# Second cross attention of a gated layer stack: the weighing product taken over four row tiles (512 columns) instead of two (256), with half of the rows X kept in DRAM meanwhile

## The chip, the cores and the metric

The kernel runs on one core of one Trainium2 chip. The metric is the device time of one execution, in microseconds (us). A core has five engines that run their own instruction streams and meet at semaphores: PE (TensorE, matrix products into PSUM), DVE (VectorE), ACT (ScalarE), POOL (GpSimd) and SP, which here only issues DMAs.

## What is computed

Sixteen batches of 128 rows by 1024 columns go through four blocks in turn, each of which adds to x. The third one is what the change touches. Cut to what matters:

```python
x = x + tanh(g_xattn[0]) * L0_xattn(layernorm(x), ctx, ctx)
x = x + tanh(g_ffn[0])   * L0_ffn(layernorm(x))
x = x + tanh(g_xattn[1]) * L1_xattn(layernorm(x), ctx, ctx, ctx)
x = x + tanh(g_ffn[1])   * L1_ffn(layernorm(x))

def L1_xattn(q, k, c, s):            # per batch: 128 channels x 1024 positions
    qp = Wq @ instance_norm(q) + bq
    kp = Wk @ instance_norm(k) + bk
    sp = Ws @ s + bs
    attn = softmax(einsum('bcn,bcm->bnm', qp, kp), axis=-1)       # 1024 x 1024
    mean = einsum('bnm,bvm->bvn', attn, sp)
    mean_sq = einsum('bnm,bvm->bvn', attn, sp * sp)
    std = sqrt(relu(mean_sq - mean * mean))
    return instance_norm(c) * std + mean
```

Everything is float32; a product is made of three passes over a high and a low part of each operand (high·high, low·high, high·low).

## The kernel before

The program is `xattn0`, `ffn(0)`, `xattn1`, `ffn(1)`, one after the other; X, all sixteen batches, stays in SBUF throughout (64 KB of each partition). The third part, `xattn1`, takes from 790 to 1448 us of the profile.

**Steps.** A batch `b` of `xattn1` has 1024 query positions, that is eight tiles of 128. They are taken two at a time: a step `h` is one such pair, four steps a batch, `i = h % 4`. There are 64 steps, and three more ahead that only fill the pipeline. All engines walk the same list of steps, each with its own code order, written out by hand; there is no planner. Each engine takes its instructions strictly in that order, so an instruction that waits holds all behind it.

**The way of one pair h.** PE multiplies queries and keys into `work_ps` (`scores(h)`, 24 products of 512 columns, called at step h-3). DVE takes the row maximum (L1732), ACT the exponential (`exp`, L1648, x_p), DVE transposes within 32x32 blocks (`turn_blocks`, L1738) and inverts the row sums (L1742). SP then moves the blocks across partitions with four DMAs (`move`, L1406, x_pt_land). ACT rounds the landed tile to its high part (`head_scores`, L1655, x_pt_h, one instruction a tile), POOL subtracts to get the low part (`tail_scores`, L1481, x_pt_l). PE weighs the values: `weigh(h)`, L1544, 48 products of 256 columns; for each of 8 key tiles and for e = 0 (values) and e = 1 (their squares) three passes. Means and squares of a pair share one PSUM bank, and the two banks alternate with h. DVE divides both by the softmax sums (L1749, L1753; the sums reach all partitions through DRAM: `write_sums`, `spread_sums`, x_rcp_all) and adds the mean to X (L1760). ACT squares the mean (`square_mean`, L1661, x_ms), and POOL subtracts (`variance`, L1491, x_std).

**What else a batch has.** At i = 0, PE projects the queries (needs POOL's `tail_weights`, L1472, x_wk_l) and, between the halves of `weigh`, the keys of batch b+1; ACT and DVE turn them into high and low parts (`head_queries` L1634, `head_x` L1607, `head_keys` L1640, `tail_keys` L1719). At i = 1, PE projects the values, ACT takes the root of the variance. POOL makes low parts of values (`tail_values`, L1476) at i = 2 and i = 3.

**Semaphores that matter.** `pv_mm` counts finished `weigh` calls, `pt_head` and `pt_tail` tiles after ACT and POOL, `x_mean`, `mean2`, `sq_out`, `var` the four statistics stages. Before, `pt_land` and `pt_l` have three slots and `pt_h` two, each for one pair; `ms` and `rcp_all` have two.

**Order in a step h before.** ACT: `head_scores(h+1)` twice, `square_mean(h-1)`, then `exp(h+3)` twice. POOL: `tail_scores(h+1)` twice, other tails, then `variance` of earlier pairs. SP: `move(h+2)`, `spread_sums(h)`, `write_sums(h+3)`. `move(h+2)` waits until `weigh(h-1)` has read its slot.

Of the kernel before, what the change touches and what calls it, by code (L numbers as in the profile page):

```python
# [19 lines left out]
P = 128  # L20
ACT = mybir.ActivationFunctionType
ALU = mybir.AluOpType
# [35 lines left out]
def updated_stats(dve, env, b, S, mv):  # L58

    six, two = env["stats"][:], env["pair"][:, 0:2]  # L60

    wait(dve, S["x_new"], b + 1)
    dve.memset(env["pair"][:, 2:3], 0.0).then_inc(S["pair_clear"], 1)
    for h in range(2):
        dve.bn_stats(six[:, 6 * h:6 * h + 6], env["X"][:, b, 512 * h:512 * h + 512]).then_inc(S["row_stats"], 1)
# [4 lines left out]
    dve.scalar_tensor_tensor(mv[:, b, :], two, 1.0, two, ALU.mult, ALU.max).then_inc(S["row_kept"], 1)  # L70
# [883 lines left out]
class LastPair:  # L954
# [3 lines left out]
    def __init__(self, env, ms, std, rcp_all, spread):  # L958
        self.env, self.S, self.acc = env, env["attention_sems"], env["acc_ps"]
        self.NB, self.N = env["X"].shape[1:]  # L960
        self.h = 4 * self.NB - 1
        self.ms, self.std, self.rcp, self.spread = ms, std, rcp_all[:, self.h % 2], spread[self.h % 2]
        self.std_last, self.ctx_last = env["last_rows"]
        self.width = self.N // 4

    def products(self, dve):
        S, h, w = self.S, self.h, self.width
        means, squares = self.acc[:, h % 2, 0:w], self.acc[:, h % 2, w:2 * w]
        by_tile, by_row = (lambda ap: ap.rearrange("p (t n) -> p t n", t=2)), (lambda ap: ap.rearrange("p (n t) -> p t n", t=2))
        dve.wait_ge(S["pv_mm"], h + 1)  # L970
        dve.wait_ge(self.spread, 16 * (h // 2 + 1))
        dve.tensor_tensor(by_tile(means), by_tile(means), by_row(self.rcp), ALU.mult).then_inc(S["mean_out"], 1)
        dve.wait_ge(S["var"], h - 1)
        dve.tensor_tensor(by_tile(self.ms[:, h % 2, 1]), by_tile(squares), by_row(self.rcp), ALU.mult).then_inc(
            S["sq_out"], 1)
        dve.wait_ge(S["mean_out"], h + 1)
        x = self.env["X"][:, self.NB - 1, 3 * w:4 * w]
        dve.scalar_tensor_tensor(x, means, self.env["tg"][:, 5:6], x, ALU.mult, ALU.add).then_inc(S["x_mean"], 1)

    def square_mean(self, act):  # L980
        S, h, w = self.S, self.h, self.width
        act.wait_ge(S["x_mean"], h + 1)
        act.wait_ge(S["var"], h - 1)
# [922 lines left out]
```

## Time and profile before

| | us |
|---|---|
| median of 3 runs | 1655.84 |
| lowest and highest | 1655.41 and 1656.80 |
| the profiled execution | 1656.3 |
| its span, first to last instruction | 1654.5 |

Busy shares of the span: PE 96%, its weight loads 86%, DVE 77%, ACT 62%, POOL 48%. The page cuts the span into 40 slices of 41 us; PE is at nine tenths or more in nearly all of them. The mean granted clock of PE is 0.989 of full speed. A PE instruction's printed duration contains the pipeline's depth; the distance from one start to the next is what a product costs in a row of them.

### The profile page before, as it was taken

How to read it: one execution, taken by the hardware profiler on the slowest of the kernel's cores; microseconds unless marked ns; L12 is line 12 of the kernel's file. 1: busy time of each engine (PE TensorE's matmuls, PEld its weight loads, DVE VectorE, ACT ScalarE, POOL GpSimd, SP SyncE). 2: the span in 40 equal slices, each digit the busy share in tenths (PEclk: the TensorE clock that was granted, in tenths of full speed). 3: DMA queues.
4: the chain of work that ended last, by engine and by line, in shares of the span. 5: the costliest groups of instructions: out<-in, count | busy, mean ns of one | idle time of the engine just before them, and what ended most of it. 6: DMA issues, size and time to landing. Idle time of an engine off the chain costs nothing. (4 is left out here: it accounts for less than half of the span.)

```text
span 1654.5 us, 26839 instructions
## 1 busy us (share of the span) xinstructions
PE 1595.4 (96%) x10027; PEld 1422.9 (86%) x10027; DVE 1265.7 (77%) x1665; ACT 1019.9 (62%) x1615; POOL 790.3 (48%) x411
## 2 busy tenths in 40 slices
PE   6999999999999699999699999999999999989998
PEld 5889998999999687888599999999999999878887
DVE  6799989998998457776677888887887888666562
ACT  6777887788777324333667777777777777531010
POOL 1444454445444300000478888878888887700000
PEclk9999999999999899999899999999999999999999
DMA  3443435232323405331465677566766666704332
GB/s 109 127 124 90 112 113 146 71 90 76 91 65 77 127 28 146 84 98 51 105 128 135 152 155 148 142 141 141 144 147 149 149 144 163 223 14 114 101 90 75
DMA packets 146789, 189.71 MB, mean 115 GB/s; under 512 B 23408, under 2 KB 114672, under 8 KB 146672
## 3 DMA queue, kind: packets, MB, share of 16 engines
q1 hardware_dynamic: 146672, 188.17, 45.2%
q8 instruction: 71, 1.16, 0.3%
q14 instruction: 46, 0.38, 0.1%
HBM read 64.31 MB, written 8.45 MB: 44 GB/s over the span
## 5 line engine op out<-in xcount | busy, mean ns | idle before, releaser
L1481 POOL TENSOR_TENSOR x_pt_l<-x_pt_land,x_pt_h 128x1024 fp32r<-128x1024 f32 x128 | 304.6, 2402 | 104.0 <-ACT x_pt_h L1655 104.0
L1544 PE MATMUL acc<-x_pt_h,x_v_h 128*128 128x256 f32 x1024 | 290.9, 284 | 2.5 <-POOL x_pt_l L1481 2.5
L1544 PE MATMUL acc<-x_pt_h,x_v_l 128*128 128x256 f32 x1024 | 291.5, 285 | 0.0
L1544 PE MATMUL acc<-x_pt_l,x_v_h 128*128 128x256 f32 x1024 | 290.5, 284 | 0.0
L271 POOL TENSOR_TENSOR a_qs<-a_qs,a_qrec 128x1024 f32<-128x1024 f32 x64 | 121.9, 1905 | 289.4 <-DVE a_qrec L617 289.4
L1544 PEld LDWEIGHTS acc<-x_pt_h,x_v_h 128*128 128x128 f32 x1024 | 194.0, 189 | 5.4 <-POOL x_pt_l L1481 2.9
L1544 PEld LDWEIGHTS acc<-x_pt_l,x_v_h 128*128 128x128 f32 x1024 | 193.4, 189 | 2.6
L1544 PEld LDWEIGHTS acc<-x_pt_h,x_v_l 128*128 128x128 f32 x1024 | 193.8, 189 | 0.0
L1732 DVE TENSOR_REDUCE x_smax<-work 128x1 f32<-128x1024 f32 x128 | 155.0, 1222 | 36.0 <-PE work L41 31.4
L1655 ACT ACTIVATE x_pt_h<-x_pt_land 128x1024 fp32r<-128x1024 f32 x128 | 128.3, 1050 | 75.8 <-PE acc L1544 60.8
L1738 DVE STREAM_TRANSPOSE x_p<-x_p 128x1024 f32<-128x1024 f32 x128 | 154.7, 1232 | 7.1 <-ACT x_p L1648 1.9
L1648 ACT ACTIVATE x_p<-work,x_smax 128x1024 f32<-128x1024 f32 x128 | 142.3, 1114 | 24.0 <-DVE x_smax L1732 23.9
L347 PE MATMUL acc<-a_mt,a_qt 128*128 128x128 f32 x1024 | 126.9, 275 | 2.9 <-issue 2.9
L1292 DVE SCALAR_TENSOR_TENSOR X<-work,tg,X 128x1024 f32 (+1 forms) x32 | 41.0, 1281 | 114.5 <-PE work L41 114.4
L347 PEld LDWEIGHTS acc<-a_mt,a_qt 128*128 128x128 f32 x1024 | 121.1, 192 | 5.2 <-issue 3.3
L361 PE MATMUL acc<-a_kt,a_ct 128*128 128x128 f32 x1024 | 122.2, 275 | 0.0
L361 PEld LDWEIGHTS acc<-a_kt,a_ct 128*128 128x128 f32 x1024 | 118.2, 192 | 0.0
L39 PE MATMUL work<-x_kp_h,x_qp_h 128*128 128x512 f32 x256 | 102.4, 400 | 8.7 <-ACT x_p L1648 4.7
L495 ACT ACTIVATE a_kt<-turn 128x1024 f32<-128x1024 f32 x64 | 65.5, 1024 | 73.4 <-PE turn L315 73.4
L39 PE MATMUL work<-f_wt_h,stage 128*128 128x512 f32 x256 | 101.6, 397 | 1.2 <-DVE stage L1267 1.1
L39 PE MATMUL work<-f_wt_h,f_xt_h 128*128 128x512 f32 x256 | 99.9, 390 | 2.0 <-DVE f_xt_l L1250 2.0
L41 PE MATMUL work<-x_kp_h,x_qp_l 128*128 128x512 f32 x256 | 101.6, 397 | 0.0
(284 smaller groups left out, 4222.3 us busy)
## 6 DMA issues: line engine op xcount, KB each, us to landing
x_pt_land<-x_p SPq DMA_DIRECT2D x256, 256.0 KB, 5.0
a_qt<-a_qb SPq DMA_DIRECT2D x256, 128.0 KB, 2.7
f_lands<-f_blocks SPq DMA_DIRECT2D x112, 128.0 KB, 2.7
stage<-in_ctx SPq DMA_DIRECT2D x17, 512.0 KB, 4.1
X<-in_x SPq DMA_DIRECT2D x16, 512.0 KB, 4.6
w_rows<-in_L_ffn_W SPq DMA_DIRECT2D x16, 512.0 KB, 7.3
x_rcp_all<-sums SPq DMA_DIRECT2D x64, 128.0 KB, 4.1
out<-X SPq DMA_DIRECT2D x16, 512.0 KB, 2.6
```

The source lines that it names most:

```text
L39: eng.matmul(out, lh, rh, start=first, stop=False)
L41: return eng.matmul(out, ll, rh, start=False, stop=last)
L271: pool.tensor_tensor(q, q, r, ALU.mult).then_inc(S["q_norm"], 1)
L347: mm = pe.matmul(acc_ps[:, half, g * P:(g + 1) * P], qt[:, half, g, j, :], mt[:, j, :], start=j == 0, stop=j == HT - 1)
L361: mm = pe.matmul(acc_ps[:, 0, columns], ct[:, t, :], kt[:, t, columns], start=t == 0, stop=t == NT - 1)
L495: act.activation(kt[:, :, j * P:(j + 1) * P], turn_ps[:].rearrange("p a (t o) -> p (a t) o", o=P), ACT.Copy).then_inc(S["kt_copied"], 1)
L1481: pool.tensor_tensor(pt_l[h % 3][:, t], pt_land[h % 3][:, t], f32(pt_h[h % 2][:, t]), ALU.subtract).then_inc(S["pt_tail"], 1)
L1544: mm = pe.matmul(out, w[:, k, e, :], moving(x, k), start=k == 0 and e == 0 and n == 0, stop=k == NT - 1 and e == 1 and n == 2)
L1648: act.activation(p[h % 2][:, :, t], flat(work_ps[t][:]).rearrange("p (a x) -> p a x", a=4), ACT.Exp, bias=smax[:, n:n + 1], accum_out=row_ ...
L1655: act.activation(pt_h[h % 2][:, t], pt_land[h % 3][:, t], ACT.Copy).then_inc(S["pt_head"], 1)
L1732: dve.tensor_reduce(smax[:, n:n + 1], work_ps[t][:], mybir.AxisListType.XY, ALU.max, negate=True).then_inc(S["s_max"], 1)
L1738: dve.transpose(p[h % 2][:, :, t], p[h % 2][:, :, t]).then_inc(S["p_blocks"], 1)
```

## The change

A unit of weighing becomes a quad q = h // 2, four row tiles. `weigh(2q)` computes the means of the whole quad into bank 0, and `weigh(2q+1)` the squares into bank 1: 24 products of 512 columns each, where there were 48 of 256. `weigh(2q)` so waits for the low parts of all four tiles (`pt_tail` 4q+4). `move`, `head_scores` and `tail_scores` run one step further ahead (h+2 at step h instead of h+1 for the last two). `pt_land`, `pt_h` and `pt_l` have two slots of four tiles (the low part overwrites the landed tile), `ms` and `rcp_all` one slot of 512. The divisions are `divide_means(q)` at odd steps and `divide_squares(q-1)` at even ones; `square_mean(q)` comes at odd step 2q+1 and waits for `var` q, that is for `variance(q-1)`, which POOL does at the end of even step 2q.

The room for the quads comes from X: only eight batches stay resident. `ffn(0)` stores batches 8 to 15 to a DRAM tensor x_mid as it finishes them. In `xattn1`, batch b uses slot b % 8; at i = 2 of batches 2 to 9 batch b-2 is stored, and at i = 3 batch b+6 is loaded over it. `ffn(1)` loads batches 0 to 7 at its start and works in the order 8 to 15, 0 to 7.

```diff
@@ LastPair @@
-    def products(self, dve): ...
-    def square_mean(self, act): ...
+    def squares(self, dve):
+        dve.wait_ge(S["pv_mm"], 2 * q + 2)
+        dve.wait_ge(S["var"], q)
+        dve.tensor_tensor(self.by_tile(self.ms[:, 1]), self.by_tile(self.acc[:, 1]), self.by_row(self.rcp), ALU.mult).then_inc(
@@ ffn @@
+            if layer == 1:
+                for k in range(HELD, NB):
+                    sp.dma_start(X[:, k, :], env["x_mid"][k - HELD]).then_inc(env["x_forth"], 16)
...
+                if layer == 0 and b >= HELD:
+                    sp.wait_ge(S["x_new"], b + 1)
+                    sp.dma_start(env["x_mid"][b], X[:, b, :]).then_inc(env["x_kept"], 16)
...
+                if layer == 1 and not (isinstance(b, int) and b <= 2):
+                    dve.wait_ge(env["x_forth"], 16 * (NB - HELD))
@@ xattn1, SP @@
             def move(h):
                 sp.wait_ge(S["p_blocks"], 2 * h + 2)
-                if h >= 3:
-                    sp.wait_ge(S["pv_mm"], h - 2)
+                if h >= 4:
+                    sp.wait_ge(S["pv_mm"], 2 * (h // 2) - 2)
...
-                if h >= 0:
-                    spread_sums(h)
+                if h >= 0 and h % 2 == 0:
+                    spread_sums(h // 2)
+                if i == 2 and 2 <= b < HELD + 2:
+                    keep_rows(b - 2)
+                if i == 3 and 2 <= b < HELD + 2:
+                    load_rows(b - 2 + HELD)
...
-                if h + 3 <= LAST:
-                    write_sums(h + 3)
+                if h + 3 <= LAST and (h + 3) % 2:
+                    write_sums((h + 3) // 2)
@@ POOL @@
                 for t in range(2):
-                    if 0 <= h + 1 <= LAST:
-                        tail_scores(h + 1, t)
+                    if 0 <= h + 2 <= LAST:
+                        tail_scores(h + 2, t)
...
-                if h >= 1 and i != 1:
-                    if i == 2:
-                        variance(h - 2)
-                    variance(h - 1)
+                if h >= 2 and h % 2 == 0:
+                    variance(h // 2 - 1)
@@ PE @@
-                    pe.wait_ge(S["pt_tail"], 2 * h + 2)
+                    if e == 0:
+                        pe.wait_ge(S["pt_tail"], 4 * q + 4)
+                    if q and e == 0:
+                        pe.wait_ge(S["x_mean"], q)
+                        pe.wait_ge(S["mean2"], q)
+                    if q and e:
+                        pe.wait_ge(S["sq_out"], q)
                 for k in tiles:
-                    for e in range(2):
...
+                    for n, (w, x) in enumerate(((vh, ph), (vh, pl), (vl, ph))):
+                        mm = pe.matmul(acc_ps[:, e], w[:, k, e, :], moving(x, k), start=k == 0 and n == 0,
@@ ACT @@
+            def square_mean(q):
+                act.wait_ge(S["x_mean"], q + 1)
+                if q:
+                    act.wait_ge(S["var"], q)
+                act.activation(ms[:, 0], acc_ps[:, 0], ACT.Square).then_inc(S["mean2"], 1)
...
-                if 0 <= h + 1 <= LAST:
-                    head_scores(h + 1, 0)
-                    head_scores(h + 1, 1)
-                if h >= 1:
-                    square_mean(h - 1)
+                if h >= 1 and h % 2:
+                    square_mean(h // 2)
...
-                if h + 3 <= LAST:
-                    exp(h + 3, 0)
-                    exp(h + 3, 1)
+                for t in range(2):
+                    if 0 <= h + 2 <= LAST and h % 2:
+                        head_scores(h + 2, t)
+                    if h + 3 <= LAST:
+                        exp(h + 3, t)
+                for t in range(2):
+                    if 0 <= h + 2 <= LAST and h % 2 == 0:
+                        head_scores(h + 2, t)
@@ DVE @@
-                if h >= 1:
-                    divide(h - 1)
-                    add_mean(h - 1)
+                if h >= 1 and h % 2:
+                    divide_means(h // 2)
+                if h >= 2 and h % 2 == 0:
+                    divide_squares(h // 2 - 1)
```

On ACT, steps i = 2 and i = 3 of a batch in the middle stand before as follows; x_pt_h is `head_scores`, x_ms `square_mean`, x_p `exp`, x_v_h a value tile and x_wk_h the scaled weights.

```order
686 L1655 ACTIVATE x_pt_h<-x_pt_land_7959 128x1024 x2
687 L1661 ACTIVATE x_ms<-acc 128x256
688 L1648 ACTIVATE x_p,x_row_sum<-work,x_smax 128x4x256 x2
689 L1628 ACTIVATE x_v_h<-x_v_land_7950 128x8x128
690 L1613 ACTIVATE x_w_scaled<-x_raw 128x128 x2
691 L1616 ACTIVATE x_wk_h<-x_w_scaled 128x256
692 L1655 ACTIVATE x_pt_h<-x_pt_land_7961 128x1024 x2
693 L1661 ACTIVATE x_ms<-acc 128x256
694 L1648 ACTIVATE x_p_7957,x_row_sum<-work,x_smax 128x4x256 x2
695 L1603 ACTIVATE stage_53<-x_ch_land 128x1024
```

And in the changed kernel, the same two steps on ACT:

```order
699 L1663 ACTIVATE x_p,x_row_sum<-work,x_smax 128x4x256 x2
700 L1670 ACTIVATE x_pt_h_7974<-x_pt_land_7976 128x1024 x2
701 L1643 ACTIVATE x_v_h<-x_v_land_7966 128x8x128
702 L1628 ACTIVATE x_w_scaled<-x_raw 128x128 x2
703 L1631 ACTIVATE x_wk_h<-x_w_scaled 128x256
704 L1676 ACTIVATE x_ms<-acc 128x512
705 L1670 ACTIVATE x_pt_h_7974<-x_pt_land_7976 128x1024
706 L1663 ACTIVATE x_p_7973,x_row_sum<-work,x_smax 128x4x256
707 L1670 ACTIVATE x_pt_h_7974<-x_pt_land_7976 128x1024
708 L1663 ACTIVATE x_p_7973,x_row_sum<-work,x_smax 128x4x256
709 L1616 ACTIVATE stage_53<-x_ch_land 128x1024
```

At i = 2 the two x_pt_h have moved behind the two x_p; at i = 3 x_ms (`square_mean`) is now the first row, and x_pt_h and x_p alternate behind it.

On POOL, the same two steps before; x_pt_l is `tail_scores`, x_v_l `tail_values`, x_std `variance` and x_wk_l `tail_weights`.

```order
155 L1481 TENSOR_TENSOR x_pt_l<-x_pt_land_7959,x_pt_h 128x1024 x2
156 L1476 TENSOR_TENSOR x_v_l<-x_v_land_7950,x_v_h 128x8x128
157 L1491 TENSOR_TENSOR x_std<-x_ms 128x256 x2
158 L1481 TENSOR_TENSOR x_pt_l_7960<-x_pt_land_7961,x_pt_h 128x1024 x2
159 L1472 TENSOR_TENSOR x_wk_l<-x_w_scaled,x_wk_h 128x256
160 L1476 TENSOR_TENSOR x_v_l<-x_v_land_7950,x_v_h 128x8x128
```

And in the changed kernel:

```order
151 L1495 TENSOR_TENSOR x_pt_l_7975<-x_pt_land_7976,x_pt_h_7974 128x1024 x2
152 L1490 TENSOR_TENSOR x_v_l<-x_v_land_7966,x_v_h 128x8x128
153 L1505 TENSOR_TENSOR x_std<-x_ms 128x512
154 L1495 TENSOR_TENSOR x_pt_l_7975<-x_pt_land_7976,x_pt_h_7974 128x1024 x2
155 L1486 TENSOR_TENSOR x_wk_l<-x_w_scaled,x_wk_h 128x256
156 L1490 TENSOR_TENSOR x_v_l<-x_v_land_7966,x_v_h 128x8x128
```

The sequence reads the same, but x_pt_l is now of the pair h+2 that SP moves in the same step, one x_std of 512 columns stands for two of 256, and the x_std of i = 2 is the `variance(q-1)` on which ACT's x_ms of i = 3 waits.

## Rows read from the trace of the kernel before

**Rows 1.** Busy time by window: us, each engine's busy us, granted clock, DMA share, GB/s.
```profile
830.00:1430.00 600.00, 599.04 (x4184) 559.77 (x4183) 483.39 (x635) 461.04 (x638) 500.07 (x254) 1.00 0.66 148
```
**Rows 2.** Timeline of PE: start us, us; 48 products of 256, then nine of 512.
```profile
1000.40 0.28 PE L1544 MATMUL acc<-x_pt_h,x_v_h 128*128 128x256 f32 x1
...
1006.17 0.40 PE L39 MATMUL work<-x_kp_h,x_qp_h 128*128 128x512 f32 x1
...
1065.89 0.40 PE L39 MATMUL work<-x_kp_h,x_qp_h 128*128 128x512 f32 x1
...
1067.96 0.39 PE L39 MATMUL work<-x_kp_h,x_qp_h 128*128 128x512 f32 x1
```
**Rows 3.** Timeline of SP's queue: the moves of steps i = 2, 3, 0, 1, 2.
```profile
1037.64 4.47 SPq L1406 DMA_DIRECT2D x_pt_land<-x_p  x4
...
1046.14 4.29 SPq L1406 DMA_DIRECT2D x_pt_land<-x_p  x4
...
1054.63 4.44 SPq L1406 DMA_DIRECT2D x_pt_land<-x_p  x4
...
1066.13 4.30 SPq L1406 DMA_DIRECT2D x_pt_land<-x_p  x4
...
1077.35 4.50 SPq L1406 DMA_DIRECT2D x_pt_land<-x_p  x4
```
**Rows 4.** Line L1406, one move each (1037, then 1085 us): issues, landings.
```profile
L1406 SPq DMA_DIRECT2D x_pt_land<-x_p x4: 615/1034/1656, 1037.6 to 1040.4; - x4
...
DMA to landing us min/median/max: 3.9/5.0/5.1
...
DMA to landing us min/median/max: 6.0/6.1/6.5
```
**Rows 5.** Timeline of ACT, step i = 0, and line L1661.
```profile
1058.98 1.12 ACT L1634 ACTIVATE x_qp_h<-turn,x_raw 128x1024 fp32r<-128x1024 f32 x1 [2.00 <-PE work L41]
1059.99 1.11 ACT L1648 ACTIVATE x_p<-work,x_smax 128x1024 f32<-128x1024 f32 x1
...
1062.17 1.07 ACT L1607 ACTIVATE stage<-X 128x1024 fp32r<-128x1024 f32 x1
1063.20 1.12 ACT L1640 ACTIVATE x_kp_h<-turn,x_raw 128x1024 fp32r<-128x1024 f32 x1
1066.15 2.01 ACT L1655 ACTIVATE x_pt_h<-x_pt_land 128x1024 fp32r<-128x1024 f32 x2 [1.83 <-PE acc L1544]
...
L1661 ACT ACTIVATE x_ms<-acc x63: 358/365/387, 829.7 to 1441.1; 128x256 f32<-128x256 f32 x63
```
**Rows 6.** Timeline of POOL, and line L1491.
```profile
1048.91 4.74 POOL L1481 TENSOR_TENSOR x_pt_l<-x_pt_land,x_pt_h 128x1024 fp32r<-128x1024 f32 x2
1053.62 0.73 POOL L1472 TENSOR_TENSOR x_wk_l<-x_w_scaled,x_wk_h 128x256 fp32r<-128x256 f32 x1
1054.31 3.39 POOL L1476 TENSOR_TENSOR x_v_l<-x_v_land,x_v_h 128x1024 fp32r<-128x1024 f32 x1
...
1083.79 2.40 POOL L1476 TENSOR_TENSOR x_v_l<-x_v_land,x_v_h 128x1024 fp32r<-128x1024 f32 x1
...
L1491 POOL TENSOR_TENSOR x_std<-x_ms x63: 725/741/1718, 847.2 to 1444.9; 128x256 f32<-128x256 f32 x63
```
**Rows 7.** Timeline of DVE beside those.
```profile
1053.85 1.58 DVE L1774 SCALAR_TENSOR_TENSOR X<-x_kn_f,x_raw,X 128x1024 f32<-128x1024 f32 x1
...
1064.35 1.29 DVE L1719 SCALAR_TENSOR_TENSOR x_kp_l<-turn,x_raw,x_kp_h 128x1024 fp32r<-128x1024 f32 x1 [0.61 <-ACT x_kp_h L1640]
...
1083.78 3.49 DVE L1767 SCALAR_TENSOR_TENSOR x_kn_f<-x_kn_f,c_sums,x_std 128x1024 f32<-128x1024 f32 x1
```
**Rows 8.** Start of the attention: PE's restart, then windows with the granted clock.
```profile
814.27 0.77 PE L39 MATMUL turn<-stage,x_wk_h 128*128 128x512 f32 x1 [5.79 <-POOL x_wk_l L1472]
...
811.40:818.10 6.70, 3.83 (x9) 3.12 (x10) 1.80 (x3) 3.40 (x5) 6.70 (x4) 0.50 0.69 140
818.30:830.00 11.70, 11.70 (x75) 10.60 (x74) 9.39 (x11) 7.58 (x10) 6.32 (x4) 1.00 0.28 67
```

More of the change, by code:

```diff
@@ L980, in square_mean @@
[L980 to L983, printed above, removed]
-        act.activation(self.ms[:, h % 2, 0], self.acc[:, h % 2, 0:w], ACT.Square).then_inc(S["mean2"], 1)
-    def variance(self, pool):
-        S, h, w = self.S, self.h, self.width
-        pool.wait_ge(S["mean2"], h + 1)
-        pool.wait_ge(S["sq_out"], h + 1)
-        pool.tensor_tensor(self.std[:, 3 * w:4 * w], self.ms[:, h % 2, 1], self.ms[:, h % 2, 0], ALU.subtract).then_inc(
-            S["var"], 1)
+    def squares(self, dve):
+        S, q = self.S, self.quad
+        dve.wait_ge(S["pv_mm"], 2 * q + 2)
+        dve.wait_ge(S["var"], q)
+        dve.tensor_tensor(self.by_tile(self.ms[:, 1]), self.by_tile(self.acc[:, 1]), self.by_row(self.rcp), ALU.mult).then_inc(
+            S["sq_out"], 1)
@@ L1195, in _ @@
             if layer == 1:
-                last_pair.square_mean(act)
                 roots(known, 1)
@@ L1218, in _ @@
             if layer == 1:
-                roots(slice(NB - 1, NB), 2)
+                act.wait_ge(S["rstd_done"], 1)
+                roots(late, 2)
             for b in range(2, NB):
@@ L1281, in body @@
                     if layer == 1:
-                        scales(slice(NB - 1, NB), 2)
+                        scales(late, 2)
+                        dve.wait_ge(S["rstd_done"], 2)
                 if left >= 2:
@@ L1302, in _ @@
             if layer == 1:
-                last_pair.products(dve)
+                last_pair.squares(dve)
             for j in range(NT):
@@ L1318, in _ @@
                 last_pair.complete(dve)
-                variances(slice(NB - 1, NB))
+                variances(late)
             paired(dve, body, NB, outside=3)
@@ L1772, in add_std @@
                 dve.wait_ge(S["u_done"], b + 1)
-                dve.wait_ge(S["x_mean"], 4 * b + 4)
-                dve.scalar_tensor_tensor(X[:, b, :], kn_f[:], sc[:, 6, b:b + 1], X[:, b, :], ALU.mult, ALU.add).then_inc(
+                dve.wait_ge(S["x_mean"], 2 * b + 2)
+                dve.scalar_tensor_tensor(row_of(b), kn_f[:], sc[:, 6, b:b + 1], row_of(b), ALU.mult, ALU.add).then_inc(
                     S["x_new"], 1)
@@ L1862, in flamingo_gated_kernel @@
         env["c_loaded"] = [ctx.enter_context(nc.semaphore(f"c_loaded{i}")) for i in range(3)]
+        env["x_kept"], env["x_forth"] = (ctx.enter_context(nc.semaphore(n)) for n in ("x_kept", "x_forth"))
+        env["x_back"] = [ctx.enter_context(nc.semaphore(f"x_back{i}")) for i in range(env["resident"])]
         env["first_sems"] = []
```

200 lines of the change are left out of this document (98 added, 102 removed).

## The prediction

> **What bounds the kernel now.** I read the windows first: between 830 and 1430 us PE is busy 599.04 of 600 us at full granted clock, while DVE, ACT and POOL have 117 to 139 us of room [rows 1]. So the attention costs what PE's products cost. The starts in PE's timeline give the price of one [rows 2]: 48 products of 256 columns from 1000.40 to 1006.17 are 5.77/48 = 0.120 us each, nine of 512 columns from 1065.89 to 1067.96 are 0.230 each. The moves in SP's queue are issued the moment that the preceding `weigh` ends, so their starts are the edges of the steps [rows 3]. With T2, T3, T0, T1 for the edges before the steps i = 2, 3, 0, 1: T2 1037.6, T3 1046.1, T0 1054.6, T1 1066.1, next T2 1077.3. A batch takes 39.7 us: 8.5, 8.5, 11.5 (two projections in it) and 11.2 (value projection). The edges have to be taken as a ring: any wait longer than its cover lengthens every batch.
>
> **PE's own work.** A step gets 24 x 0.230 = 5.52 instead of 5.77 us, 0.25 less, 1.0 less a batch and 16 in all 64 steps. The Trainium skill ("TensorE: Matmul & The Clock Gate", Wait — 56ns, not 53.3ns?) gives a product N columns at 2.4 GHz plus about 2.5 ns; by that the 1536 products saved would be worth 3.8 us instead of 16. The row differs from the page (0.230 against an estimate of 0.216 from it for 512 columns), and the sum goes by the row.
>
> **What the change puts in the way.** Three orders come together. SP may issue the first move of a quad, `move(2q+2)`, only at T(2q), because its slot is read by `weigh(2q-1)`. POOL's `tail_scores` of that pair now stands in the same step, ahead of `variance(q-1)`. And ACT's next step begins with `square_mean(q)`, which waits for exactly that variance. Behind it on ACT are both heads of the quad's second half and both exponentials that PE's next scores need. Before, the landed pair had a whole step until its head was due, and variances had a second slot. Walked through with T2 = 0:
>
> 1. The last of four DMAs is issued 2.8 us after the first and lands 5.1 us later [rows 4]: 7.9.
> 2. First head, 1.04 (half of the pair's 2.01, with overlap) [rows 5]: 8.9.
> 3. Two tails on POOL, 4.74 [rows 6]: 13.7.
> 4. One value tail: 2.40 or 3.39 [rows 6]. The long one stands beside DVE's L1774, which reads two SBUF tiles; in the other pair DVE's L1767 was stretched to 3.49 instead [rows 7]. In the new step DVE has ended its L1767 by about 8, so I take 2.4: 16.1. (The Trainium skill, "GPSIMD Engine Reference", Specifications, says that POOL shares its SBUF interfaces with VectorE and collides with instructions of two SBUF inputs. The two rows agree; if they collided here the batch would be 1.0 longer, 14 us in all.)
> 5. `variance`, 512 columns: 0.74 at 256 and 2.40 for a 1024-column subtraction on POOL [rows 6]; on the line between them 1.3: 17.4.
> 6. `square_mean` at 512 columns, by the same line on ACT between 0.365 and about 1.05 [rows 5]: 0.6: 18.0.
> 7. Head of the second half 1.04: 19.0. The exponential and the second head fit beside the first tail.
> 8. Two tails 4.74, then `tail_weights` 0.73 [rows 6]: 24.5. With 0.05 or so for each of the handovers, 24.8.
>
> Only then may PE project the queries of the next batch, since it waits for those weights. PE itself would be at T0 after 2 x 8.3 = 16.6. So PE idles 8.2 us there, each batch.
>
> **The clock.** After such idle time PE comes back slow: at the start of the attention it had idled 5.8 us, restarted at 814.27, and the granted clock was 0.50 from 811.4 to 818.1 and 1.00 after [rows 8]; 0.50 is the 1.2 GHz level. That is 3.9 us at half speed, 1.95 lost. I charge 1.95 a batch; the bounds are 0 and 3.4 (all of a 6.8 us stretch behind the restart).
>
> **The keys.** At i = 0 the two heads stand ahead of `head_x` and `head_keys` on ACT. From PE's restart: projection and scores, 18 products, 4.1, with 0.3 until ACT sees them and 1.95 for the clock: 6.4; `head_queries` 1.0, two exponentials 2.2 (1059.99 to 1062.17) [rows 5], two heads 2.0, `head_x` 1.0, `head_keys` 1.1, `tail_keys` 1.3 [rows 7]: 15.1. PE's own work would be through at 11.5 - 0.5 + 1.95 = 13.0 and now waits until 15.2. Before, the same row ended 0.4 us ahead of need (1064.35 + 1.29 against 1066.1). Step i = 1 then takes 11.2 - 0.25 = 11.0.
>
> **Sum.** 24.8 + 15.2 + 11.0 = 51.0 a batch against 39.7, 11.3 more; from T2 of batch 0 to T2 of batch 14 that is 14 x 11.3 = 158. At the start PE's first projection (814.27 before [rows 8]) waits for `tail_weights`, ahead of which POOL now has a value tail and one more pair of tails: 2.40 + 4.74 [rows 6] = 7.1, and late keys make it 9. In the last batch there is no projection; `weigh(60)` waits for the same chain to 23.8 and starts slow, so the next T2 is at 23.8 + 1.95 + 2 x 5.5 = 36.8 instead of 31.3 (2 x 8.5, then a step of 8.5 and a bare `weigh` of 5.8), 5.5 more; `weigh(62)` waits for the tails of the last pair, for which I add 2.5: 8. The profiled execution's own time is 1656.3 (span 1654.5 and 1.8 around it), 0.5 above the median of the runs, which is nothing here: 1656.3 + 158 + 9 + 8 = 1831, and I say **1830**.
>
> **What I cost at nothing.** DVE has two wide divisions and one addition less overhead than before and waits at the edges. The stores of `ffn(0)` are issued after `x_new`, and the next move waits for blocks that DVE makes after it anyway. The eight loads of `ffn(1)` have from about 1450 to 1489, when batch 3 is normalized; if that cover failed it would cost up to 5. In the attention, batches 2 to 9 move one more MB each; the store is issued behind the move that is in the chain. The one landing in the chain took 7.9 here and 3.0 + 6.5 = 9.5 at 1085 us [rows 4]; the long one would cost 1.6 a batch, 22 in all.
>
> **Rivals.**
> - *A shorter ring.* The waits are real, but PE's clock stays up and the keys are ready: 24.8 + 11.0 + 11.0 = 46.8, or 14 x 7.1 = 99, with 7 and 6 at the ends 1768. For it: short idle gaps may leave the clock alone. Against: 8.2 us of idle is more than the 5.8 that did slow it. Half of it (keys late, no clock loss) gives 49.1 a batch and about 1803.
> - *A second ring through DVE.* At T2 the move also needs the last transposed block, which by my walk is ready only 0.7 us earlier (PE's restart + 25.4 against 26.2). If landings take 9.5 us, it and the move of step 0 run late together: about 53 a batch, 14 x 13.3 = 186, with 20 at the ends 1862.
> - *Faster: PE stays the bound.* If the variance were through before ACT asks (POOL has 4 us free a batch on average), all waits would be covered: 1656.3 - 16 + 9 at the start = 1649. It decides at the variance: it would have to end by 8.3 + 1.5 after T2, when `x_mean` is there, while the landing alone takes 7.9 and three POOL instructions follow. Against it stands the whole list above; for it only that I may have misread a wait.
> - *The change doesn't do what it says*: products of 512 columns with strided rows cost 0.240 and PE gains nothing. Then 16 is missing from a case in which PE is the bound, 1665; in the ring it moves the time by under 10.
>
> **Chances.** My sum with its neighbours (1795 to 1850) 0.60; the shorter ring 0.12; the second ring and anything longer 0.18; PE stays the bound 0.06; 512 costs as much as before with PE the bound, 0.01; other small outcomes 0.03. About 0.2%, 3.3 us, is what a measurement of this kernel can tell from no change. Faster 0.06, same 0.02, slower 0.92. The range takes the shorter ring's upper part and the second ring: 1780 to 1870.
>
> **What would show it.** In the profile of the changed kernel: PE idle some 8 us before its projection of the queries in each batch, released by POOL's x_wk_l, and some 2 us before the scores of i = 1, released by DVE's x_kp_l; ACT idle some 8 us before x_ms at i = 3, released by POOL's x_std; the granted clock at a half after each long gap; the same step of successive batches 51 us apart; the products of 512 columns 0.230 apart. I am wrong if ACT's x_ms never waits for x_std, or if PE's share of the window stays near 100%.

## The result, and the profile after

| | before | after |
|---|---|---|
| median, us | 1655.62 (1653.96 to 1656.80, 4 runs) | 1852.57 (1851.13 to 1855.49, 4 runs) |
| profiled execution, its span | 1656.30, 1654.5 | 1855.49, 1853.7 |
| mean granted clock of PE | 0.989 | 0.946 |

The ratio is 1.1192, with a 95% interval of 1.1175 to 1.1209: slower by 197 us. The forecast was 1830 and its range 1780 to 1870.

From the page of the changed kernel: busy times, the slices of PE and its clock, then three groups (busy, mean ns | idle before them, and what ended it).

```profile
PE 1628.1 (88%) x8491; PEld 1362.9 (74%) x8491; DVE 1265.5 (68%) x1569; ACT 1009.1 (54%) x1583; POOL 775.3 (42%) x379
...
PE   7999999999998999967788777787887777879999
...
PEclk9999999999999999978998888889998888989999
...
L1495 POOL TENSOR_TENSOR x_pt_l<-x_pt_land,x_pt_h 128x1024 fp32r<-128x1024 f32 x128 | 305.9, 2411 | 320.2 <-ACT x_pt_h L1670 320.2
...
L1557 PE MATMUL acc<-x_pt_h,x_v_h 128*128 128x512 f32 x512 | 206.1, 402 | 8.4 <-POOL x_pt_l L1495 8.4
...
L39 PE MATMUL turn<-stage,x_wk_h 128*128 128x512 f32 x60 | 33.0, 550 | 141.9 <-POOL x_wk_l L1486 141.9
```

The last row is most of the result in one line: 141.9 us in which PE waits, before the query projection, for the low part of the projection weights. The window of [rows 1] and the waits of PE over the whole trace (us in total, times, longest) say the same:

```profile
830.00:1430.00 600.00, 479.03 (x2072) 382.17 (x2071) 365.64 (x412) 343.12 (x463) 368.07 (x170) 0.91 0.49 122
```
```profile
PE turn L39 <- POOL x_wk_l L1486: 141.9, 15, 11.4
PE work L39 <- issue: 22.8, 15, 1.6
PE work L39 <- ACT x_p L1663: 9.4, 3, 4.7
PE acc L1557 <- POOL x_pt_l L1495: 8.4, 1, 8.4
```

PE was busy 599 of these 600 us and is busy 479; no other engine gained, each of them idles more than before. No engine became the bound: the batch is a ring of waits.

**Where the 199 us of span lie.** PE's first query projection starts 6.0 us later than in [rows 8] (820.28 against 814.27). The fifteenth starts at 1559.49, and at 1373.41 before: 739.2 us for 14 batches against 559.1, which is 52.8 a batch against 39.9, and 180.1 in all. From there to the first rows that `ffn(1)` writes it is 127.6 us against 114.4, 13.2 more. Together 199.3; the parts before and behind the second attention add nothing.

**One batch.** Timelines of the queue, ACT, POOL and DVE of the changed kernel, from the edge T2 at 1110.40 (in brackets the idle time before, and what ended it):

```profile
1110.40 4.45 SPq L1405 DMA_DIRECT2D x_pt_land<-x_p  x4
```
```profile
1118.90 2.01 ACT L1670 ACTIVATE x_pt_h<-x_pt_land 128x1024 fp32r<-128x1024 f32 x2 [1.95 <-DMA x_pt_land<-x_p]
...
1128.45 0.60 ACT L1676 ACTIVATE x_ms<-acc 128x512 f32<-128x512 f32 x1 [5.56 <-POOL x_std L1505]
1128.95 1.05 ACT L1670 ACTIVATE x_pt_h<-x_pt_land 128x1024 fp32r<-128x1024 f32 x1
1129.89 1.11 ACT L1663 ACTIVATE x_p<-work,x_smax 128x1024 f32<-128x1024 f32 x1
```
```profile
1120.04 4.76 POOL L1495 TENSOR_TENSOR x_pt_l<-x_pt_land,x_pt_h 128x1024 fp32r<-128x1024 f32 x2 [7.94 <-ACT x_pt_h L1670]
1124.75 2.39 POOL L1490 TENSOR_TENSOR x_v_l<-x_v_land,x_v_h 128x1024 fp32r<-128x1024 f32 x1
1127.09 1.27 POOL L1505 TENSOR_TENSOR x_std<-x_ms 128x512 f32<-128x512 f32 x1
1130.07 4.67 POOL L1495 TENSOR_TENSOR x_pt_l<-x_pt_land,x_pt_h 128x1024 fp32r<-128x1024 f32 x2 [1.71 <-ACT x_pt_h L1670]
1134.70 1.72 POOL L1486 TENSOR_TENSOR x_wk_l<-x_w_scaled,x_wk_h 128x256 fp32r<-128x256 f32 x1
```
```profile
1134.38 1.45 DVE L1790 SCALAR_TENSOR_TENSOR X<-x_kn_f,x_raw,X 128x1024 f32<-128x1024 f32 x1
...
1149.74 1.28 DVE L1736 SCALAR_TENSOR_TENSOR x_kp_l<-turn,x_raw,x_kp_h 128x1024 fp32r<-128x1024 f32 x1 [2.43 <-ACT x_kp_h L1655]
```

Read in this order, one instruction starts as the one above it ends, from the landing through POOL to ACT and back to POOL, without a gap over 0.2 us. PE stands at the end of it. Its timeline shows the restart, one of the first products back at full speed, the scores of the next step, and two products of that step's weighing that lie 22 products apart:

```profile
1136.56 0.76 PE L39 MATMUL turn<-stage,x_wk_h 128*128 128x512 f32 x1 [9.39 <-POOL x_wk_l L1486]
...
1140.21 0.40 PE L39 MATMUL work<-x_kp_h,x_qp_h 128*128 128x512 f32 x1
...
1151.13 0.47 PE L39 MATMUL work<-x_kp_h,x_qp_h 128*128 128x512 f32 x1 [1.59 <-issue]
...
1156.85 0.40 PE L1557 MATMUL acc<-x_pt_l,x_v_h 128*128 128x512 f32 x1
...
1162.08 0.40 PE L1557 MATMUL acc<-x_pt_h,x_v_l 128*128 128x512 f32 x1
```

The 1.59 before 1151.13 is put down to "issue", but x_kp_l ends at 1151.02 (1149.74 + 1.28), and PE starts 0.1 later: it waited for the keys. The granted clock, in windows (columns as in [rows 1]):

```profile
1129.60:1139.80 10.20, 3.24 (x8) 2.59 (x9) 4.88 (x5) 4.48 (x7) 9.73 (x5) 0.50 0.37 70
1139.80:1150.00 10.20, 9.74 (x42) 7.38 (x40) 6.30 (x7) 7.16 (x9) 4.41 (x3) 1.00 0.31 68
```

A stretch of 10.2 us at the lower level (1.2 GHz) begins 2.4 us into the idle time; most of it falls into the idle time itself, and 3.2 us of work are done in it.

**The mean of 14 batches.** The batch shown is a short one. From the edge T2 to PE's restart it takes 26.1 us on the mean of the second to the fifteenth restart (24.6 to 27.2). From a restart to the first scores of i = 1 it takes 15.2 (14.6 to 15.9, the first to the fourteenth), and from there to the next T2 11.5: 52.8 in all.

### The profile page after: what moved, and what is told of

The parts are those of the page before. It is cut to its first block and busy times, and to the rows that moved or that the text cites. A ratio compares the mean times of both kernels' runs of the same rounds, so it can differ in the third digit from the quotient of the medians.

```text
span 1853.7 us, 23443 instructions
## 1 busy us (share of the span) xinstructions
PE 1628.1 (88%) x8491; PEld 1362.9 (74%) x8491; DVE 1265.5 (68%) x1569; ACT 1009.1 (54%) x1583; POOL 775.3 (42%) x379
## 5 line engine op out<-in xcount | busy, mean ns | idle before, releaser
L1557 PE MATMUL acc<-x_pt_h,x_v_h 128*128 128x512 f32 x512 | 206.1, 402 | 8.4 <-POOL x_pt_l L1495 8.4
L1557 PE MATMUL acc<-x_pt_h,x_v_l 128*128 128x512 f32 x512 | 205.4, 401 | 0.0
L1557 PE MATMUL acc<-x_pt_l,x_v_h 128*128 128x512 f32 x512 | 205.1, 401 | 0.0
L1670 ACT ACTIVATE x_pt_h<-x_pt_land 128x1024 fp32r<-128x1024 f32 x128 | 131.6, 1055 | 70.4 <-DMA x_pt_land<-x_p 70.4
L39 PE MATMUL turn<-stage,x_wk_h 128*128 128x512 f32 x60 | 33.0, 550 | 141.9 <-POOL x_wk_l L1486 141.9
L39 PE MATMUL work<-x_kp_h,x_qp_h 128*128 128x512 f32 x256 | 111.3, 435 | 36.3 <-issue 22.8
L39 PEld LDWEIGHTS turn<-stage,x_wk_h 128*128 128x128 f32 x60 | 14.9, 248 | 153.2 <-issue 148.3
L1557 PEld LDWEIGHTS acc<-x_pt_h,x_v_h 128*128 128x128 f32 x512 | 96.7, 189 | 32.6 <-POOL x_pt_l L1495 8.8
L1287 DVE SCALAR_TENSOR_TENSOR X<-work,tg,X 128x1024 f32 (+1 forms) x32 | 41.0, 1281 | 114.5 <-PE work L41 114.4
L1557 PEld LDWEIGHTS acc<-x_pt_h,x_v_l 128*128 128x128 f32 x512 | 96.7, 189 | 24.9
L1557 PEld LDWEIGHTS acc<-x_pt_l,x_v_h 128*128 128x128 f32 x512 | 96.8, 189 | 24.3
L40 PE MATMUL work<-x_kp_l,x_qp_h 128*128 128x512 f32 x256 | 108.7, 425 | 0.0
```

What stands on the lines that cost most here:

```text
L39: eng.matmul(out, lh, rh, start=first, stop=False)
L40: eng.matmul(out, lh, rl, start=False, stop=False)
L1557: mm = pe.matmul(acc_ps[:, e], w[:, k, e, :], moving(x, k), start=k == 0 and n == 0, stop=k == NT - 1 and n == 2)
L1670: act.activation(of(pt_h, h, t), of(pt_land, h, t), ACT.Copy).then_inc(S["pt_head"], 1)
```

## The experiments

The orders that follow are those of the small engines and, from `heads_first` on, also that of PE's own products within a weighing. But for `no_rows` each kernel does the whole computation. The kernel before ran again beside each group of experiments, with medians between 1655.33 and 1658.73, and the ratios use those runs. The period of a batch is read the same way for all: first and last start of the low part of the projection weights on POOL, over 14.

| kernel | median us (runs) | ratio to before, 95% | period us |
|---|---|---|---|
| before | 1655.62 (4) | | 39.94 |
| changed | 1852.57 (4) | 1.1192, 1.1175 to 1.1209 | 52.73 |
| no_rows | 1852.79 (2) | 1.1170, 1.1138 to 1.1203 | 52.56 |
| v_first | 1829.30 (2) | 1.1029, 1.0989 to 1.1069 | 51.29 |
| exp_first | 1840.31 (1) | | 52.26 |
| std_later | 1866.33 (4) | 1.1272, 1.1253 to 1.1292 | 53.58 |
| weights_keys | 1772.12 (1) | | 47.21 |
| order_all | 1698.27 (2) | 1.0239, 1.0209 to 1.0268 | 42.62 |
| order_all_2 | 1673.37 (4) | 1.0111, 1.0094 to 1.0129 | 41.06 |
| heads_first | 1662.85 (6) | 1.0050, 1.0030 to 1.0069 | 40.36 |
| heads_first_2 | 1664.83 (10) | 1.0045, 1.0030 to 1.0061 | 40.38 |
| ctx_first | 1647.66 (5) | 0.9955, 0.9942 to 0.9969 | 39.36 |

**Does the traffic to DRAM cost anything?** `no_rows` leaves out the stores and loads of X inside the attention.

```diff
-                if i == 2 and 2 <= b < HELD + 2:
-                    keep_rows(b - 2)
-                if i == 3 and 2 <= b < HELD + 2:
-                    load_rows(b - 2 + HELD)
```

> Left out of the computation: in the attention the rows X are neither stored to DRAM nor loaded back (batches 8 to 15 work on the rows of 0 to 7, and the last part reads the stored copies of 8 to 15), so eight stores and eight loads of 512 KB each are gone from the attention. My theory: they are behind the move in the chain and cost at most the 0.6 us by which landings at i = 2 are later than before, in 8 of 14 batches: 1845 to 1853. Rival (DMA traffic delays the landings and is a main part of the loss): 30 us or more less, under 1825.

1852.79 against 1852.57, and PE's wait for x_wk_l is nearly the 141.9 of the changed kernel:

```profile
PE turn L39 <- POOL x_wk_l L1482: 138.8, 15, 11.3
```

The rows that go out and come back inside the attention are no main part of the loss. At T2 the moves take 8.0 us on the mean without this traffic and 8.2 with it. By the periods it costs 2 us of the 197, and by the two ratios with their intervals at most some 10.

**Is it the wait for the variance?** POOL computes `variance` ahead of the pair's tails:

```diff
 @@ POOL @@
+                if h >= 2 and h % 2 == 0:
+                    variance(h // 2 - 1)
                 for t in range(2):
                     if 0 <= h + 2 <= LAST:
                         tail_scores(h + 2, t)
...
-                if h >= 2 and h % 2 == 0:
-                    variance(h // 2 - 1)
```

> Only edit: on POOL the variance of an even step stands ahead of the step's tails instead of at its end, so square_mean no longer waits for the landing of the same step. My theory (the ring of landing, heads, tails and weights): behind the variance the next landing is almost as late; the second half's move is issued about 8.9 us after T2 and lands at 17.4, its heads start there instead of at 18.6. PE's restart at i = 0 comes 1.1 us earlier, 15 us in all: about 1837. Rival (the wait of x_ms for x_std is itself the cost): ACT's 139.6 us of waiting for x_std come back, 1713 to 1740. By both, ACT's wait for x_std falls to near nothing; they differ in whether a wait for the landing takes its place.

23 us of the 197 go, 8 more than I expected, and still only an eighth of the loss. The trace of this kernel shows why not more. On POOL and on ACT:

```profile
1110.35 1.30 POOL L1505 TENSOR_TENSOR x_std<-x_ms 128x512 f32<-128x512 f32 x1 [7.56 <-DVE x_kn_f L1783]
1111.60 4.74 POOL L1495 TENSOR_TENSOR x_pt_l<-x_pt_land,x_pt_h 128x1024 fp32r<-128x1024 f32 x2
1116.30 2.36 POOL L1490 TENSOR_TENSOR x_v_l<-x_v_land,x_v_h 128x1024 fp32r<-128x1024 f32 x1
1119.24 4.67 POOL L1495 TENSOR_TENSOR x_pt_l<-x_pt_land,x_pt_h 128x1024 fp32r<-128x1024 f32 x2 [0.59 <-ACT x_pt_h L1670]
```
```profile
1113.48 0.58 ACT L1676 ACTIVATE x_ms<-acc 128x512 f32<-128x512 f32 x1
...
1118.11 1.06 ACT L1670 ACTIVATE x_pt_h<-x_pt_land 128x1024 fp32r<-128x1024 f32 x1 [4.05 <-DMA x_pt_land<-x_p]
```

ACT's x_ms no longer waits for x_std, and the wait of 5.56 us at i = 3 is gone. (At i = 1 a wait of 3.1 us stays, now for DVE's mean.) At once the heads behind x_ms wait 4.05 us for the landing of the next move, and over the trace ACT's waits for such landings rise from 70.4 to 143.5 us: the ring has a second arm through SP, nearly as long. So a wait of 5.56 us was worth 1.4 a batch.

**The exponentials alone.** In odd steps ACT computes both before `square_mean`.

```diff
 @@ ACT @@
-                if h >= 1 and h % 2:
-                    square_mean(h // 2)
                 for t in range(2):
-                    if 0 <= h + 2 <= LAST and h % 2:
-                        head_scores(h + 2, t)
                     if h + 3 <= LAST:
                         exp(h + 3, t)
+                if h >= 1 and h % 2:
+                    square_mean(h // 2)
                 for t in range(2):
-                    if 0 <= h + 2 <= LAST and h % 2 == 0:
+                    if 0 <= h + 2 <= LAST:
                         head_scores(h + 2, t)
```

> One order alone is changed against the changed kernel: in odd steps ScalarE computes the exponentials of the next scores ahead of the square of the means, so that it does not wait for the standard deviation before them. My theory expects the 1.3 us of the variance and 0.6 us of the square to leave the way from the landed weights to the turn of the scores in the odd steps only; the last event before TensorE's restart is then still the second pair of tails and the weights' tail on GpSimd, which stand behind the variance there, so little is won: 1.0 to 1.9 us a batch, 1825 to 1840. The rival, that the exponentials are what TensorE is waiting for, expects more than 60 us less.

12 us less in a single run, just beyond the slow end of the 1825 to 1840 expected. The exponentials' new place isn't what gave them. In passing the edit moved DVE's work, and x_wk_l now took 0.72 us instead of 1.72, which alone is worth up to 14:

```profile
L1486 POOL TENSOR_TENSOR x_wk_l<-x_w_scaled,x_wk_h x15: 715/719/728, 819.4 to 1551.0; 128x256 fp32r<-128x256 f32 x15
```

The start of x_wk_l comes 24.8 us after T2 on the mean of 14 batches, and came after 24.3 in the changed kernel. So the chain ahead of it became 0.5 us longer, and only the shorter x_wk_l turned this into a gain. That the time is near the one expected is luck.

**Is the 1.72 us of x_wk_l a collision with DVE?** In the changed kernel its median is 1.715, and DVE's L1790 runs beside it (rows above). Here L1790 stands one step later on DVE:

```diff
 @@ DVE @@
                     turn_blocks(h + 3, 1)
                     invert_sums(h + 3)
+                if i == 0 and b >= 2:
+                    add_std(b - 2)
                 if i == 0 and inside(b + 1):
                     tail_keys(b + 1, turn_ps)
...
-                if i == 3 and b >= 1:
+                if h == LAST:
                     add_std(b - 1)
```

> The changed kernel with one VectorE instruction elsewhere: the addition of the standard deviation into X (two operands in SBUF, 1.45 us) stands at step i=0 of the next batch, behind the turning of the weights' blocks, and not at the end of step i=3. In the changed kernel it runs at 1134.38 while GpSimd computes the tail of the projection weights at 1134.70, which takes 1.72 us there in 13 of 15 batches and 0.73 us alone, and TensorE's restart waits for that. My theory, that the two engines slow each other where both read SBUF, expects the tail at 0.73 us again and 1.0 us a batch less, 14 us: 1834 to 1842. The rival, that the 1.72 us come from something else (the transfer landing, or GpSimd's own switch of operation), expects no change: 1850 to 1855.

The cause was right and the time wrong. Line L1486 and DVE's timeline of this kernel:

```profile
L1486 POOL TENSOR_TENSOR x_wk_l<-x_w_scaled,x_wk_h x15: 723/735/744, 819.1 to 1569.2; 128x256 fp32r<-128x256 f32 x15
```
```profile
1150.52 3.14 DVE L1790 SCALAR_TENSOR_TENSOR X<-x_kn_f,x_raw,X 128x1024 f32<-128x1024 f32 x1
1153.58 1.27 DVE L1736 SCALAR_TENSOR_TENSOR x_kp_l<-turn,x_raw,x_kp_h 128x1024 fp32r<-128x1024 f32 x1
```

All fifteen x_wk_l take 0.74 again, so they had lost 1.0 us to the neighbour. But L1790 now runs beside POOL's two x_pt_l, takes 2.89 us on the mean where it took 1.44, and stands directly ahead of x_kp_l, which PE waits for. The two x_pt_l beside it lose too: 5.72 us from 1150.17, where such a pair took 4.76 above. The kernel is 14 us slower, not 14 faster. I had asked what the instruction leaves behind and not what it is put in front of.

**Two feeders of PE ahead of the big blocks.** POOL takes `tail_weights` before the second pair of tails, ACT takes `head_x` and `head_keys` before the heads at i = 0.

```diff
 @@ POOL @@
+                if i == 3 and inside(b + 2):
+                    tail_weights(b + 2)
                 for t in range(2):
                     if 0 <= h + 2 <= LAST:
                         tail_scores(h + 2, t)
...
-                if i == 3 and inside(b + 2):
-                    tail_weights(b + 2)
 @@ ACT @@
-                for t in range(2):
-                    if 0 <= h + 2 <= LAST and h % 2 == 0:
-                        head_scores(h + 2, t)
                 if (i == 0 or h == -3) and inside(b + 2):
                     head_x(b + 2)
                 if i == 0 and inside(b + 1):
                     head_keys(b + 1, turn_ps)
+                for t in range(2):
+                    if 0 <= h + 2 <= LAST and h % 2 == 0:
+                        head_scores(h + 2, t)
```

> Two edits of order alone: on POOL tail_weights stands ahead of the tails of i = 3, and on ACT head_x and head_keys ahead of the two heads of i = 0. My theory: PE can project at T0 + 0 and takes the scores as the exponentials come, weigh(4b+4) then waits for the tails at about 24.5 after T2, the keys are in time, and the batch is bound by the ring of landings and variances on ACT, 46.3 us instead of 52.8: 14 x 6.5 = 91 less, about 1762. Rival (the landing and the variance alone set the period, what stands last on POOL does not matter): less than 2 us a batch, 1825 or more.

80 us less in a single run, 10 short of my figure. PE's wait for x_wk_l falls from 141.9 to 48.6 (that tail now takes 0.72 here too), and 35.3 come back at PE's next projection, that of the keys, as a wait for the context rows' tail:

```profile
PE turn L39 <- POOL x_wk_l L1486: 48.6, 15, 6.7
PE turn L39 <- POOL stage L1482: 35.3, 15, 2.6
```

**All orders together.** `v_first`, `exp_first` and `weights_keys` in one, and the value tail of i = 2 ahead of the tails too.

> Orders alone, with the quads, the slots and the DRAM traffic of the changed kernel kept: on POOL the value tail of i = 2, tail_weights of i = 3 and the variance stand ahead of the step's tails; on ACT both exponentials stand ahead of square_mean and the heads in odd steps, and head_x and head_keys ahead of the heads at i = 0. My theory: every wait has its cover again but for about 1.1 us before weigh(4b+4); about 40 us a batch, 1665 to 1675. Rival (single slots and the DRAM traffic are what costs, not the order): these stay, so the batch stays above 45 us, over 1740.

154 us of 197 are back. The three parts alone gave 23, 12 and 80 (the last two from single runs), together 116, and two of them shared the shorter x_wk_l. The 38 us above their sum are not shown to come from the three together, since the fourth edit, the value tail of 2.4 us a batch, was never tried alone. In `v_first` it held nothing up: POOL idled 0.59 us behind it. My 1665 to 1675 was too low; two waits were left, each under 3 us, in every batch. The second is put down to "issue" but is the wait for x_pt_l before the weighing of i = 0.

```profile
PE turn L39 <- POOL stage L1482: 24.6, 15, 1.7
PE acc L1557 <- issue: 21.3, 15, 2.8
```

**The last waits, one after another.** `order_all_2` puts `tail_ctx` ahead by a step and `write_sums` behind the move:

```diff
 @@ SP @@
                     move(h + 2)
+                    if h % 2:
+                        write_sums((h + 2) // 2)
...
-                if h + 3 <= LAST and (h + 3) % 2:
-                    write_sums((h + 3) // 2)
 @@ POOL @@
-                if i == 0 and inside(b + 1):
-                    tail_ctx(b + 1)
...
+                if i == 3 and inside(b + 2):
+                    tail_ctx(b + 2)
                 if i == 3 and inside(b + 1):
                     tail_values(b + 1, 1)
```

> This is order_all with two orders more: the context rows of the batch after next are rounded on GpSimd at step i=3, ahead of the second value tail, where they were rounded at i=0 behind it; and SyncE hands on the sums of a pair of heads behind the next move of weights and not ahead of it. In order_all TensorE waits 1.64 us a batch before the keys' projection for that rounding (23.0 us in all) and about 1.4 us a batch before the weighing of step i=0, whose tails end late because the move before it was issued behind the sums (21.3 us in all). My theory, that the whole cost of the change is the order of work on the small engines around the four-head products, expects both waits to go: some 3 us a batch times 14, or 42 us, so about 1656 (1650 to 1668), the time of the kernel before. The rival, that the wide products themselves or the larger transfers leave a floor above before, expects the time to stay within 10 us of order_all's 1698.

25 of the 42 us came. The wait for the context rows' tail is gone; the other one stayed at 24.3. In the batch read, the two x_pt_l end at 1104.17, PE starts at 1104.28, and they took 5.58 us, with DVE's addition of the standard deviation (L1788 here) beside their start. `heads_first` lets PE start without the tails:

```diff
 @@ PE, weigh @@
-                        pe.wait_ge(S["pt_tail"], 4 * q + 4)
+                        pe.wait_ge(S["pt_head"], 4 * q + 4)
...
                 for k in tiles:
-                    for n, (w, x) in enumerate(((vh, ph), (vh, pl), (vl, ph))):
...
+                    for n, w in enumerate((vh, vl)):
+                        pe.matmul(acc_ps[:, e], w[:, k, e, :], moving(ph, k), start=k == 0 and n == 0, stop=False)
+                if tiles[0] == 0 and e == 0:
+                    pe.wait_ge(S["pt_tail"], 4 * q + 4)
+                for k in tiles:
+                    mm = pe.matmul(acc_ps[:, e], vh[:, k, e, :], moving(pl, k), start=False, stop=k == NT - 1)
```

> order_all_2 with the products of one weighing in another order: for the first pair of heads the products with the rounded weights (with the values' head and with their tail, 16 of 24) come first, and those with the weights' tail last, so that TensorE waits only for the weights' rounding before the first of them and for GpSimd's tails behind them. In order_all_2 the one wait of TensorE left in a batch is 1.78 us before the weighing of step i=0 (24.3 us in 15), for tails that end at 1104.17 where the heads of the same weights ended at 1099.4. Eight products of a half, at 0.236 us each, are 1.9 us of work that needs no tail. My theory expects that wait to be gone: 1.6 to 1.8 us a batch times 14, 22 to 25 us, so 1648 to 1652, a few us below the kernel before. The rival, that the wait comes back elsewhere in the same ring since GpSimd itself is late, expects 1665 or more.

10.5 us of the 22 to 25, and so short of both the expectation and the rival. The wait of 1.78 us went, and since PE now comes earlier to the keys' projection, it waits there:

```profile
PE turn L39 <- POOL stage L1482: 10.1, 12, 1.2
```

`heads_first_2` moves that projection from the middle of the weighing to behind its first twelve products, all of the kind that needs no tail.

> heads_first with the keys' projection at step i=0 put between twelve products with the rounded weights and the remaining twelve (four with the rounded weights, then the eight with their tails), where it stood between the two halves of the tiles, each with its own four tail products. In heads_first the wait of 1.78 us is gone but 0.8 us came back behind it: TensorE waits in 12 batches, 10.1 us in all, for the context rows' tail (2.40 us on GpSimd from 1102.37, behind the last tails of the weights), since the projection is reached 2.8 us after the weighing began and before the tails were waited for. Here both tails have 2.8 us and the projection's own 1.4 us more of cover. My theory, that the rest of the loss is that wait and some microseconds at the two ends of the loop, expects 0.5 to 0.8 us a batch less, 8 to 11 us: 1652 to 1656, the time of the kernel before. The rival, that the ring through GpSimd has no slack left and the wait moves on again, expects 1660 or more.

1664.83: no gain, as the rival said in the number. The wait is 11.1 us in 14 batches; the context tail was as late as ever, since it stood behind two tails on POOL. `ctx_first` changes that order itself:

```diff
 @@ POOL, and the same for head_ctx and head_scores on ACT @@
+                if i == 3 and inside(b + 2):
+                    tail_ctx(b + 2)
                 for t in range(2):
                     if 0 <= h + 2 <= LAST:
                         tail_scores(h + 2, t)
...
-                if i == 3 and inside(b + 2):
-                    tail_ctx(b + 2)
```

> heads_first_2 with the context rows' head (ScalarE) and tail (GpSimd) at step i=3 ahead of the weights' heads and tails and not behind them. In heads_first_2 TensorE still waits 0.8 us in 14 batches (11.1 us in all) for that tail, which stands behind the two weights' tails on GpSimd (4.9 us from 1097.46 in heads_first), while GpSimd had been idle for 1.1 to 1.6 us before them; the weights' tails are wanted only some 5 us after their end. My theory, that each wait left is a matter of the order on GpSimd, expects the 0.8 us a batch to go and nothing to take its place: 10 us, 1653 to 1657, within 0.2% of the kernel before. The rival, that GpSimd's ring has no slack in any order, expects 1660 or more again.

1647.66, better than expected and faster than the kernel before by 0.45% (0.31 to 0.58). Windows of this kernel:

```profile
830.00:1370.00 540.00, 540.00 (x2480) 438.48 (x2479) 461.70 (x496) 413.38 (x560) 444.58 (x206) 1.00 0.66 161
```

PE is busy in all 540 us, at the full clock, as it was before the change. The period is 39.36 against 39.94, and 14 x 0.58 = 8.1 us is about the 7.7 us gained.

PE's starts show where they come from. From the second query projection to the fifteenth a batch takes 39.82 us before and 39.27 here. Of this 0.55 the weighing has 0.47: added up from each of its products to the next start of PE, it takes 23.32 us a batch before and 22.85 here. In a row of them the products are 0.1204 and 0.2380 apart on the mean, so 192 x 0.1204 = 23.12 against 96 x 0.2380 = 22.85 is 0.27, and the other 0.20 lies in the steps out of such rows. The new order of the passes isn't what made them cheaper, since the wide products of the changed kernel are 0.238 apart in the old order. Nor could the orders alone have given the kernel before much: PE idles 0.96 of 600 us there [rows 1]. So this is about what the wide products themselves are worth. 205 us lay between it and the changed kernel, all of them in the order of instructions, with the same number and width of products.

## Why the prediction was right, and where its sizes were off

By its own steps:

- **PE bounds the kernel before; the batch is a ring.** Right, and `ctx_first` shows it from the other side: with the same products and every feeder early enough, PE's own work sets the time again.
- **PE's own gain, 1.0 a batch.** Too large. I priced 512 columns from the scores, 0.230 [rows 2]. The weighing's products are (1162.08 - 1156.85) / 22 = 0.238 apart, so 24 of them are 5.71 us and not 5.52, against 5.77 before. By that 0.2 to 0.3 a batch is left; `ctx_first` has 0.58, of which 0.47 is the weighing's. The rival "0.240 and PE gains nothing" was nearly true of the price, though not of the time. I had given it 0.01.
- **Landing, 7.9.** 8.5 in the batch shown: the last DMA landed 5.7 us after its issue, not 5.1. The 16 moves at T2 took 7.6 to 9.5, 8.2 on the mean. Before, the same moves took 7.8 on the mean, and in `no_rows` 8.0, so a part of what is missing is the traffic of the rows X, which I had costed at nothing.
- **Head, two tails, value tail 2.4, variance 1.3, square 0.6.** As worked out: the tails 4.76, the others 2.39, 1.27 and 0.60. The choice of 2.4 over 3.39 for the value tail was right, for all but the last of 32 value tails. Second tails 4.67. ACT waits for the variance 15 times at the place named (i = 3), for 5.5 us or more where I had some 8, and 15 times at i = 1, mostly for 3.2, which the walk did not have:

```profile
ACT x_ms L1676 <- POOL x_std L1505: 139.6, 30, 7.0
```

- **`tail_weights`, 0.73.** This step failed in size: 1.72 in 13 of 15 batches. I had looked for a neighbour only for the value tail. DVE's L1790 reads two SBUF tiles and had moved beside this tail. `std_later` and `exp_first` show that without it the tail takes 0.74 and 0.72. By the Trainium skill ("GPSIMD Engine Reference", Specifications) POOL shares its SBUF interfaces with VectorE and contends with instructions of two SBUF inputs. The trace agrees with the rule: 1.72 us beside L1790 and 0.74 without it.
- **T2 to PE's restart, 24.8.** 26.2 (1136.56 - 1110.40); the landing has 0.6 of the difference and the weights' tail 1.0. On the mean of 14 batches it is 26.1, and the 1.3 too little are 0.3 of landing and 1.0 of the weights' tail. PE's idle time is 9.4 where I had 8.2.
- **The clock, 1.95.** The restart has 3.24 us at half speed, so 1.6 lost. The rival without a clock loss is out.
- **Restart to T1, 15.2.** 14.6 in the batch shown, 15.2 on the mean of 14. That PE waits for the keys is right, 15 times, up to 1.6 us.
- **Step i = 1, 11.0.** 11.5 on the mean, 11.4 in the batch shown. The dearer products are 0.2 of the difference. The rest is where the step begins: I took 11.2 from move to move, but PE's first scores start 0.24 ahead of that move (1065.89 against 1066.13 [rows 2, rows 3]), and it is from there that the late keys hold the step up.
- **Period and sum.** 1.3 in the chain to the restart, nothing in the part behind it and 0.5 in step i = 1 make 52.8 instead of 51.0, 14 times: 180 instead of 158, which is nearly all of the 23 us by which 1830 fell short. Start 6.0 for 7.1; from the last restart on 13.2 where the sum had 8 and 1.9 for late keys. Small, and in both directions.
- **What was costed at nothing.** The DRAM traffic inside the attention cost some 2 us by the periods (`no_rows`). The divisions at 512 columns took 1.1 us each and stand nowhere in the chain of the batch shown. The loads of `ffn(1)` found the same cover: nothing is lost behind its first rows.

**The rivals.** PE stays the bound: not in the kernel as written, but in `ctx_first`, at 1647.66, where my estimate for that case was 1649. That these agree is luck: the estimate has 16 us of gain less 9 lost at the start, and `ctx_first` gains 8 and loses nothing there. Its point of decision, though, was not the variance, as I had put it: `v_first` takes that wait away and gets 23 of 197 us. A shorter ring: no, the clock and the keys both cost. The second ring through DVE: 1862 was nearer to the result than my own sum, but for another reason. Its landing of 9.5 us came at T2 in one batch of 16. Its arm was there, within 0.3 us: at the next T2 the last block is ready at 1162.24 (its transpose starts at 1160.99 and takes 1.25) and the weighing ends by 1162.48 (1162.08 + 0.40). `v_first` shows what a second arm does, there the one through SP: it caps what a single repair brings.

What stays open: what each order of `order_all` is worth within the whole, the value tail's above all, and the kernel before was not run with the orders of `ctx_first`.

## What to carry to other kernels

A wider unit needs all of its inputs before its first product, so every small instruction that stands on another engine between its last input and that product moves onto the path. When PE is at 99% and a unit is doubled, walk the batch once around the ring and sort each small engine's list by who waits for what: first those on which PE waits next (here 0.7 us of weight rounding behind 4.7 us of tails), then the large blocks that are wanted later. Judge such repairs together: here one of them alone made a chain longer (`exp_first`) and another put its instruction in front of what PE needed next (`std_later`), while all orders together won back the whole loss. Each of the last waits came back further on until none was left. Where a product has several passes, begin with those whose operands are ready first.

## What was not expected of the hardware

- The same 512 columns cost PE 0.230 us from the keys' tiles and 0.238 in the weighing, where the moving operand is a strided view. Whether the stride is the cause was not tried.
- POOL's subtraction of 256 columns goes from 0.73 to 1.72 us beside a DVE instruction with two SBUF operands, and that instruction itself from 1.26 alone to 3.14 beside POOL's tails. Who pays changes from place to place: at 1134 us of the changed kernel POOL lost 1.0 and DVE 0.2, at 1150 of `std_later` DVE lost 1.9 and POOL 1.0.
- A gap of 9.4 us in PE's work was followed by 3.2 us of work at half speed. So the clock cost much less than the gap itself: 1.6 us lost against 9.4.
